# Layer 0's attention spread over eight pipeline steps, with the mask, the gate and the normalise on other engines

## What was changed

The causal mask, as bf16, is added by a second matmul with the identity into the scores' bank; maximum and exponential read that bank directly, and there are two of them. The gate is multiplied into the value weights once. GpSimd normalises and adds epsilon. The steps of a tile are 8 apart in place of 5, so that an engine uses mostly what others made a step earlier; the next layer starts one step later. The fills on GpSimd move from ahead of the loop to steps 4, 6, 8 and 10, the bias split goes from step 2 to one operation in each of steps 18 to 23, and GpSimd's six quantising operations come every second step from 15.

```diff
@@ -143,6 +143,8 @@
     def bn_second(self, dve, t):
         C, g = self.core, self.base + t
         dve.wait_ge(C.bn_done, g + 1)
+        if g >= 2:
+            dve.wait_ge(C.xh_done, g - 1)
         self.nc.vector.bn_aggr(C.mv[t % 2][:, :], C.bn[t % 2][:, :]).then_inc(C.mv_done, 1)
 
     def bn_third(self, dve, t):
@@ -160,12 +162,21 @@
         self.nc.gpsimd.tensor_tensor(C.rstd[t % 2][:, :], C.var[t % 2][:, :], minus_half[:, :],
                                      ALU.pow).then_inc(C.rstd_done, 1)
 
-    def ln_norm(self, dve, t):
+    def ln_rstd(self, pool, t, minus_half):
+
         C, g = self.core, self.base + t
-        dve.wait_ge(C.rstd_done, g + 1)
+        pool.wait_ge(C.mv_done, g + 1)
         if g >= 2:
-            dve.wait_ge(C.xtr_done, g - 1)
-        self.nc.vector.tensor_scalar(C.xh[t % 2][:, :], C.x(t), C.mv[t % 2][:, 0:1],
+            pool.wait_ge(C.rstd_done, g - 1)
+        self.nc.gpsimd.tensor_scalar_add(C.var[t % 2][:, :], C.mv[t % 2][:, 1:2], EPS).then_inc(C.var_done, 1)
+        self.ln_pow(pool, t, minus_half)
+
+    def ln_norm(self, eng, t, ops=None):
+        C, g = self.core, self.base + t
+        eng.wait_ge(C.rstd_done, g + 1)
+        if g >= 2:
+            eng.wait_ge(C.xtr_done, g - 1)
+        (ops or self.nc.vector).tensor_scalar(C.xh[t % 2][:, :], C.x(t), C.mv[t % 2][:, 0:1],
                                      C.rstd[t % 2][:, :], ALU.subtract, ALU.mult).then_inc(C.xh_done, 1)
 
...
-        self.ps = core.bank[6]
+        self.ps = core.bank[7]
-    def split_biases(self, dve):
+    def split_biases(self, dve, i):
...
-        dve.wait_ge(self.core.rows_loaded, 16)
-        dve.wait_ge(self.core.made, 1)
-        nc.vector.tensor_copy(bias3[0:1, :], rows[:, :]).then_inc(chain, 1)
-        dve.wait_ge(chain, 1)
-        nc.vector.tensor_tensor(left[:, 0, :], rows[:, :], bias3[0:1, :], ALU.subtract).then_inc(chain, 1)
-        dve.wait_ge(chain, 2)
-        nc.vector.tensor_copy(mid[:, :], left[:, 0, :]).then_inc(chain, 1)
-        dve.wait_ge(chain, 3)
-        nc.vector.tensor_copy(bias3[32:33, :], mid[:, :]).then_inc(chain, 1)
-        nc.vector.tensor_tensor(left[:, 1, :], left[:, 0, :], mid[:, :], ALU.subtract).then_inc(chain, 1)
-        dve.wait_ge(chain, 5)
-        nc.vector.tensor_copy(bias3[64:65, :], left[:, 1, :]).then_inc(chain, 1)
+        if i == 0:
+            dve.wait_ge(self.core.rows_loaded, 16)
+            dve.wait_ge(self.core.made, 1)
+            nc.vector.tensor_copy(bias3[0:1, :], rows[:, :]).then_inc(chain, 1)
+        elif i == 1:
+            dve.wait_ge(chain, 1)
+            nc.vector.tensor_tensor(left[:, 0, :], rows[:, :], bias3[0:1, :], ALU.subtract).then_inc(chain, 1)
+        elif i == 2:
+            dve.wait_ge(chain, 2)
+            nc.vector.tensor_copy(mid[:, :], left[:, 0, :]).then_inc(chain, 1)
+        elif i == 3:
+            dve.wait_ge(chain, 3)
+            nc.vector.tensor_copy(bias3[32:33, :], mid[:, :]).then_inc(chain, 1)
+        elif i == 4:
+            dve.wait_ge(chain, 3)
+            nc.vector.tensor_tensor(left[:, 1, :], left[:, 0, :], mid[:, :], ALU.subtract).then_inc(chain, 1)
+        else:
+            dve.wait_ge(chain, 5)
+            nc.vector.tensor_copy(bias3[64:65, :], left[:, 1, :]).then_inc(chain, 1)
 
     def sums(self, dve):
         dve.wait_ge(self.core.l0_loaded, 16)
@@ -417,24 +436,29 @@
 
 def layer0_attention(core, k, quant, i):
 
-    nc, LAG = core.nc, 5
+
+
+    nc, LAG = core.nc, 8
     S = Stream(core, "a0", i)
     xT = core.xT_att
     qT, V, E, PT = (S.two(n, [P, P]) for n in ("qT", "V", "E", "PT"))
-    nmax, ssum, rinv, coef = (S.two(n, [P, 1]) for n in ("nmax", "ssum", "rinv", "coef"))
-    psX, psO, psQ, psV, psS, psPT = core.bank[:6]
-    q_done, q_copied, v_done, v_copied, s_done, masked, max_done, exp_done, rinv_done, coef_done, \
+    nmax, ssum, rinv = (S.two(n, [P, 1]) for n in ("nmax", "ssum", "rinv"))
+    psX, psO, psQ, psPT, psV = core.psX, core.psO, core.bank[2], core.bank[5], core.bank[6]
+    psS = core.bank[3], core.bank[4]
+    q_done, q_copied, v_done, v_copied, s_done, max_done, exp_done, rinv_done, \
         ptr_done, pt_copied = (S.sem(n) for n in (
-            "q_done", "q_copied", "v_done", "v_copied", "s_done", "masked", "max_done", "exp_done",
-            "rinv_done", "coef_done", "ptr_done", "pt_copied"))
+            "q_done", "q_copied", "v_done", "v_copied", "s_done", "max_done", "exp_done",
+            "rinv_done", "ptr_done", "pt_copied"))
 
     def gpsimd(pool, s):
+        if live(s, 2):
+            S.ln_norm(pool, s - 2, nc.gpsimd)
         if live(s, 1):
             if s == 1:
                 pool.wait_ge(core.made, 1)
-            S.ln_pow(pool, s - 1, k["minus_half"])
-        if 15 <= s < 21:
-            quant.first(pool, s - 15)
+            S.ln_rstd(pool, s - 1, k["minus_half"])
+        if s >= 15 and s % 2 == 1 and s < 27:
+            quant.first(pool, (s - 15) // 2)
 
     def project_q(pe, t, p):
         pe.wait_ge(core.xT_done, t + 1)
@@ -445,17 +469,23 @@
         nc.tensor.matmul(psQ[:, 0:P], k["A0"][:, :], xT[p][:, :], start=True, stop=True).then_inc(q_done, 1)
 
     def project_v(pe, t):
+        if t == 0:
+            pe.wait_ge(core.a0_ready, 2)
+        if t >= 1:
+            pe.wait_ge(v_copied, t)
+        nc.tensor.matmul(psV[:, 0:P], core.ctx(t), k["wv_gated"][:, :], start=True, stop=True).then_inc(v_done, 1)
+
+    def scores(pe, t, p):
         if t % XCHUNK == 0:
             pe.wait_ge(core.ctx_loaded[t // XCHUNK], 16)
-        if t >= 1:
-            pe.wait_ge(v_copied, t)
-        nc.tensor.matmul(psV[:, 0:P], core.ctx(t), k["l0_wv"][:, :], start=True, stop=True).then_inc(v_done, 1)
-
-    def scores(pe, t, p):
+        if t == 0:
+            pe.wait_ge(core.filled, 2)
         pe.wait_ge(q_copied, t + 1)
-        if t >= 1:
-            pe.wait_ge(masked, t)
-        nc.tensor.matmul(psS[:, 0:P], qT[p][:, :], core.ctx(t), start=True, stop=True).then_inc(s_done, 1)
+        if t >= 2:
+            pe.wait_ge(exp_done, t - 1)
+        nc.tensor.matmul(psS[p][:, 0:P], qT[p][:, :], core.ctx(t), start=True, stop=False)
+        nc.tensor.matmul(psS[p][:, 0:P], k["identb"][:, :], k["causal_bf"][:, :], start=False, stop=True)\
+            .then_inc(s_done, 1)
 
     def transpose_p(pe, t, p):
         pe.wait_ge(exp_done, t + 1)
@@ -470,99 +500,74 @@
         nc.tensor.matmul(psO[:, 0:P], PT[p][:, :], V[p][:, :], start=True, stop=True).then_inc(core.o_done, 1)
 
     def tensor(pe, s):
-        q = s % 2
-        if s == 0:
-            pe.wait_ge(core.first_loaded, 16)
         if s == 13:
             quant.total(pe)
-        if live(s, 4):
-            scores(pe, s - 4, q)
+        if live(s, 8):
+            values(pe, s - 8, s % 2)
+        if live(s, 3):
+            S.x_transpose(pe, s - 3, k["ident"])
+        if live(s, 4):
+            project_q(pe, s - 4, s % 2)
         if live(s, 5):
-            transpose_p(pe, s - 5, 1 - q)
-        if live(s, 3):
-            project_q(pe, s - 3, 1 - q)
-        if live(s, 5):
-            values(pe, s - 5, 1 - q)
-        if live(s, 3):
-            project_v(pe, s - 3)
-        if live(s, 2):
-            S.x_transpose(pe, s - 2, k["ident"])
+            scores(pe, s - 5, (s - 5) % 2)
+        if live(s, 7):
+            transpose_p(pe, s - 7, (s - 7) % 2)
+            project_v(pe, s - 7)
 
     def scalar(act, s):
-        q = s % 2
-        if live(s, 5):
-            t, p = s - 5, 1 - q
+        if live(s, 6):
+            t, p = s - 6, s % 2
+            act.wait_ge(max_done, t + 1)
+            if t >= 2:
+                act.wait_ge(ptr_done, t - 1)
+                act.wait_ge(rinv_done, t - 1)
+            nc.scalar.activation(E[p][:, :], psS[p][:, 0:P], ACT.Exp, bias=nmax[p][:, :],
+                                 accum_out=ssum[p][:, :]).then_inc(exp_done, 1)
+        if live(s, 3):
+            t, p = s - 3, (s - 3) % 2
+            act.wait_ge(core.xtr_done, t + 1)
+            if t >= 2:
+                act.wait_ge(q_done, t - 1)
+            nc.scalar.copy(xT[p][:, :], psX[:, 0:P]).then_inc(core.xT_done, 1)
+        if live(s, 4):
+            t, p = s - 4, s % 2
+            act.wait_ge(q_done, t + 1)
+            if t >= 2:
+                act.wait_ge(s_done, t - 1)
+            nc.scalar.copy(qT[p][:, :], psQ[:, 0:P]).then_inc(q_copied, 1)
+        if live(s, 7):
+            t, p = s - 7, (s - 7) % 2
             act.wait_ge(ptr_done, t + 1)
             if t >= 2:
                 act.wait_ge(core.o_done, t - 1)
             nc.scalar.copy(PT[p][:, :], psPT[:, 0:P]).then_inc(pt_copied, 1)
-        if live(s, 3):
-            t, p = s - 3, 1 - q
-            act.wait_ge(q_done, t + 1)
-            if t >= 2:
-                act.wait_ge(s_done, t - 1)
-            nc.scalar.copy(qT[p][:, :], psQ[:, 0:P]).then_inc(q_copied, 1)
-        if live(s, 4):
-            t, p = s - 4, q
-            act.wait_ge(max_done, t + 1)
```

(162 more changed lines are left out.)

## The program it belongs to

```
h = layernorm(x)
q, k, v = h @ w_q, ctx @ w_k, ctx @ w_v
scores = q @ k.T / sqrt(128);  scores = where(causal, scores, -inf)
x = x + tanh(g_xattn[0]) * (softmax(scores) @ v)
...
x = x + tanh(g_ffn[0]) * bitlinear2(silu(conv1d(bitlinear1(layernorm(x)))))
```

## Where the time went without the edit

| | us |
|---|---|
| profiled execution / its span | 1322.78 / 1321.0 |
| busy: TensorE, VectorE, ScalarE, GpSimd | 1275.8, 849.3, 740.3, 324.2 |
| VectorE busy of 60 to 70 us (a steady stretch of the first attention) | 9.02 |
| TensorE, ScalarE, GpSimd busy of 60 to 70 us | 9.26, 7.27, 3.10 |
| granted clock of TensorE, 30-35, 35-40, 40-50, 50-60, 60-70, 80-90 us | 0.93, 0.73, 0.90, 0.76, 1.00, 0.66 |
| GpSimd busy, 40 to 50 us (weight quantising) | 8.03 |
| normalisations begun by VectorE between 40 and 75 us | 16 |
| GpSimd's power for the inverse deviation, mean | 0.556 |
| a GpSimd operation with a scalar on 128x1, mean | 0.196 |

### Its profile

One profiled execution on the slowest core, in us unless ns is written; L12 is line 12 of the kernel. 1 busy time (PEld: TensorE's weight loads), 2 busy tenths in 40 slices (PEclk: granted clock), 3 DMA queues, 4 the chain that ended last, 5 costly groups with the idle time before them and its releaser, 6 DMA issues.

```text
span 1321.0 us, 32958 instructions
## 1 busy us (share of the span) xinstructions
PE 1275.8 (97%) x11620; PEld 895.7 (68%) x11620; DVE 849.3 (64%) x2931; ACT 740.3 (56%) x1836; POOL 324.2 (25%) x457
## 2 busy tenths in 40 slices
PE   6889999999999999999899999999999999999999
PEld 4643332666666666666577677777777788779998
DVE  6877787343443443443788877776678888865554
ACT  4546666556555555555344588887446666652221
POOL 3411120112212221221444422222232222211110
PEclk9889999899999999999999999999999999989999
DMA  9000000000000000000000000000000000000000
GB/s 347 4 1 1 1 1 1 1 2 1 1 1 1 1 1 1 1 1 1 2 1 1 2 2 2 2 2 2 2 2 2 2 2 3 1 2 16 16 18 21
DMA packets 10465, 15.69 MB, mean 12 GB/s; under 512 B 577, under 2 KB 8769, under 8 KB 9922
## 3 DMA queue, kind: packets, MB, share of 16 engines
q1 hardware_dynamic: 10306, 13.61, 3.0%
HBM read 11.51 MB, written 2.10 MB: 10 GB/s over the span
## 4 chain that ended last, share of the span: by engine, by line
PE 89%; issue 5%; POOL 2%; DVE 2%; ACT 1%; DMA 0%; POOLq 0%; DVEq 0%; ACTq 0%
PE ps L851 9%; PE ps L1277 9%; PE ps L860 9%; PE ps L625 7%; PE ps L1290 5%; PE psO L894 5%; PE psO L1306 4%; PE ps L872 4%; PE ps L1261 3%; PE psO L1667 3%; PE psX L177 3%; PE psO L1054 2%; PE ps L1647 2%; PE ps L1649 2%; PE ps L884 2%
## 5 line engine op out<-in xcount | busy, mean ns | idle before, releaser
L160 POOL TENSOR_TENSOR rstd<-var,minus_half 128x1 f32<-128x1 f32 x256 | 142.1, 555 | 488.1 <-DVE var L153 488.0
L797 DVE TENSOR_REDUCE a_rmax<-ps 128x8 f32<-128x512 f32 x64 | 44.3, 692 | 222.3 <-PE ps L872 222.3
L839 POOL TENSOR_TENSOR E<-E,a_rinv 128x512 f32<-128x512 f32 x64 | 66.6, 1062 | 314.5 <-DVE a_rinv L975 314.5
L851 PE MATMUL ps<-context,AT 128*128 128x128 f32 x1024 | 128.5, 285 | 0.6 <-ACT T L920 0.5
L851 PEld LDWEIGHTS ps<-context,AT 128*128 128x128 f32 x1024 | 121.5, 195 | 7.0 <-issue 5.1
L1277 PE MATMUL ps<-Kg,Qj 128*64 128x256 f32 x1024 | 124.6, 385 | 0.4 <-DVE E L804 0.2
L168 DVE TENSOR_SCALAR xh<-residual,mv,rstd 128x128 f32<-128x128 f32 x256 | 91.7, 358 | 47.2 <-POOL rstd L160 43.8
L860 PE MATMUL ps<-B,context 128*64 128x512 f32 x512 | 120.1, 605 | 0.0
L1375 ACT COPY PT<-ps 128x512 f32<-128x512 f32 x128 | 68.8, 590 | 84.0 <-PE ps L1290 84.0
L920 ACT COPY T<-ps 128x512 f32<-128x512 f32 x128 | 75.0, 587 | 55.8 <-PE ps L851 55.8
L625 PE MATMUL ps<-WJ,f_xpad 128*64 128x512 f32 x384 | 104.4, 626 | 0.0
(11 more groups left out here) (212 smaller groups left out, 2858.9 us busy)
## 6 DMA issues: line engine op xcount, KB each, us to landing
pack_others<-in_others SPq DMA_DIRECT2D x1, 3485.0 KB, 18.6
residual<-in_x SPq DMA_DIRECT2D x8, 256.0 KB, 6.6
context<-in_ctxT SPq DMA_DIRECT2D x8, 256.0 KB, 6.5
pack_l_att<-in_l_att SPq DMA_DIRECT2D x1, 2048.0 KB, 10.8
out_x<-residual SPq DMA_DIRECT2D x16, 128.0 KB, 1.8
pack_l_ffn<-in_l_ffn SPq DMA_DIRECT2D x1, 1280.0 KB, 9.2
pack_first<-in_first SPq DMA_DIRECT2D x1, 324.0 KB, 2.8
row_biases<-in_row_biases SPq DMA_DIRECT2D x1, 3.0 KB
```

The lines of the kernel that those rows point to most:

```text
L160: self.nc.gpsimd.tensor_tensor(C.rstd[t % 2][:, :], C.var[t % 2][:, :], minus_half[:, :], ALU.pow).then_inc(C.rstd_done, 1)
L797: nc.vector.tensor_reduce(nmax[p][:, 8 * hf:8 * hf + 8], psS[hf][:, :].rearrange("p (h k) -> p h k", k=SEQ), AX.X, ALU.max).then_inc(max_d ...
L851: last = nc.tensor.matmul(psM[j % 2][:, h * P:(h + 1) * P], k["AT"][:, 4 * j + h, :], core.ctx(t), start=True, stop=True)
```

## Expected

No engine was full in the first attention; the copy of V would close the step's loop. Steady steps 3 us and start 3 to 4 us gained, extra step 1 to 2 us lost: about 5 us saved, 1317 us (1308 to 1325).

## Timing with the edit

The kernel needs nearly the same time, 0.39% more.

The changed kernel takes 1326.77 us (median of 17 runs, 1323.03 to 1332.01) against 1321.54 us before (17 runs, 1317.51 to 1323.84): ratio 1.0039, 95% interval 1.0025 to 1.0053. It is slower by about 5 us. The profiled execution took 1323.37 us, near the fastest of its 17, with a span of 1321.6 us and a mean granted clock of 0.992; the one shown of before took 1322.78 us at 0.987. The two pages are therefore read for the shape of the work, and the medians for the size of the difference.

The account below looks back on a forecast made before the run.

Parts of the forecast that it names:

- VectorE has most of the work, and four of its operations leave the step: First attention's steady step, 1.87 us: VectorE has most work; mask add, normalise, epsilon add and gate product leave it.
- The copy of V closes the new loop at 1.72 us, the loop through the residual comes out alike, and 0.15 us a step over some 20 steps saves 3 us: First attention's undisturbed steps: next values need V's copy, about 1.72 us; VectorE's residual loop alike; 3 us saved.
- The start gains 3 to 4 us, net of what the spread fills give back: First attention's start: TensorE's waits of 4.2 us behind memsets and 2.9 us behind bias split move; 3 to 4 us gained.
- GpSimd's step is 1.45 us, within the step: GpSimd in the first attention: normalise 0.61 us, power 0.56 us, epsilon add about 0.2 us; some 1.45 us with gaps.
- The quantising costs as much as before: Weight quantising on GpSimd: twelve steps of about 2.2 us, excess 5 us, as large as before between 40 and 60 us.
- The extra step before the next layer costs 1 to 2 us: Passage from the first attention to the next layer: one extra step, a loss of 1 to 2 us.
- The named danger, GpSimd's normalise delaying every step,: Slower case, 1331 us, chance 0.14: GpSimd's normalise under load delays every step by 0.4 us and quantising steps pay in full.

## Review

### Why the prediction was wrong

The forecast was 1317 us, about 5 us saved, between 1308 and 1325; 1326.77 us against 1321.54 before is 5 us lost, outside the range and on the other side.

**Main cause.** In the relaid step TensorE's first work is the values, the product of P, the softmax weights, with V. They wait for three things made late in the step before: ScalarE's copy of V, its copy of the transposed P, and the residual, VectorE's add of the last product to x, which frees the bank that the values write. The whole of TensorE's step lies in that loop. At TensorE's high level (granted clock 1.00 in 60 to 80 us, a pair of matmuls 0.39 us) the loop takes 1.87 us, exactly the step of the kernel before, so the VectorE work taken out buys nothing; at its low level (a pair 0.63 us) it takes 2.98 us. Putting the transpose of P, the V projection and their copies early in the step, and the residual ahead of the maximum, made these 1.76 and 2.35 us, and the kernel went from 1326.77 to 1320.96 us, level with before (ratio 1.0002, interval 0.9992 to 1.0011).

The traces show only a part of these 5.8 us: with the orders changed, the profiled execution reaches the feed-forward's first residual at 101.26 us, the changed kernel at 103.22. The rest lies in executions without a trace: the changed kernel's took 1323.0 to 1332.0 us, those with the orders changed 1320.5 to 1323.3. At like granted clock, 0.985 to 0.987, they took 1324.9 to 1332.0 and 1320.5 to 1323.3.

**A second cause, shown in part,** is GpSimd's constant fills in the loop. With them put back ahead of it alone, the first eight steps took 18.55 in place of 21.18 us and the kernel 1323.74 us; but that interval (1.0010 to 1.0029) overlaps the changed kernel's (1.0025 to 1.0053), and at the feed-forward's first residual the lead was gone. The new orders and the moved fills were not run together.

In the two profiled executions, changed against before, the start gains 3.2 us, the next eight steps lose 5.7, the ten with the quantising 0.8, the next eleven 1.8, the passage into the feed-forward gains 2.5 and the rest of the kernel 2.0: 0.6 us lost in all.

Step by step:

- *VectorE has most of the work, and four of its operations leave the step.* This names the fullest engine and not the loop. What set the 1.87 us of the kernel before was a round trip: epsilon on VectorE, power on GpSimd, normalise back on VectorE, which starts 0.04 us after the power ends. VectorE's own work from the normalise to the end of the epsilon add is 1.20 us of it (62.26 to 63.46 us), so less work there would have shortened that loop; but the new layout closes another. Moving the normalise alone to GpSimd in the kernel before cut the step to 1.58 us and the kernel to 1314.21 us. The change does contain this move, and loses its gain elsewhere.
- *The copy of V closes the new loop at 1.72 us, the loop through the residual comes out alike, and 0.15 us a step over some 20 steps saves 3 us.* This is the step that failed. The loops are the right ones, but mis-sized: the residual's measured 1.87 us, from the values at 70.69 to those at 72.56 us; with the residual moved alone, the copies closed it at 1.81. So the 3 us were nothing. And the sum was made at one clock only: the same loop at the low level, 1.1 us a step longer, was not priced, though the stretches of the trace before showed a granted clock of 0.66 to 0.93.
- *The start gains 3 to 4 us, net of what the spread fills give back.* This term failed too. The first maximum came 3.2 us earlier, but the next eight steps took 21.2 us in place of 15.5. The fills of step 10 hold GpSimd 2.6 us ahead of a normalise, and TensorE's pairs were at 0.63 us until 24 us (in the kernel before 0.58 at 20.24 us is the last long one).
- *GpSimd's step is 1.45 us, within the step.* The normalise took 0.81 us undisturbed and 0.84 on the mean, not 0.61, a figure read from a row of another operation, and the round is 1.76 us. That is the floor of the new layout, seen bare only once the order was changed. It did not set the pace of the undisturbed steps as changed.
- *The quantising costs as much as before.* From tile 8 to 18 the steps took 26.8 us (26.0 before): nearly right. The next eleven tiles took 1.8 us longer (22.83 against 21.04); the last parts of the quantising and of the bias split now fall there, which is the likely reason, not tested alone.
- *The extra step before the next layer costs 1 to 2 us.* It does not show: from the maximum of tile 29 to the feed-forward's first residual it is 20.0 us, against 22.6 before, where TensorE's granted clock was 0.66 in 80 to 90 us.
- *The named danger, GpSimd's normalise delaying every step,* was the wrong one: put back on VectorE alone, it left the changed kernel at 1327.56 us, and the same move made by itself in the kernel before is faster.

What stays open: the share of the lower clock in the median. Five of the 17 runs of the changed kernel were granted 0.992 and took 1323.0 to 1323.5 us; of 40 runs of the kernel before, taken beside the experiments, two were granted 0.992 and took 1317.74 and 1317.97 us. At like clock the loss is thus still 5 us. But the changed kernel also had runs down to 0.979 (1330.5 us), and the 40 of before none under 0.986. Why some executions keep the level and others lose it was not found out. Open, too, is what keeps the run with the orders changed 6.8 us above the kernel before with the normalise moved alone.

### What to carry to other kernels

In a software pipeline, first find the loop: follow from one work to the same work one step later, across engines, through every buffer that must be free, and add it up at both of TensorE's levels. Taking work from the fullest engine helps only if that work lies in the loop; spreading a chain over more steps is no cure when the last work of a step feeds the first of the next, so order each engine's step so that what the next step needs first is made first. Fill constants where an engine is idle anyway, ahead of the loop, not between two links of a chain: here that shortened the first eight steps by 2.6 us, though the gain in the whole was not clear of noise.

### What the runs showed of the hardware that was not expected

- The granted clock reads 1.00 from the start, but the matmuls run at the low level's length: a pair takes 0.63 us at 22.33 us, as it does at 33.17 us in the run with the normalise back on VectorE, where 0.50 is granted. The durations, not the clock's column, show the start. The Trainium skill, "TensorE: Matmul & The Clock Gate", Part 1, says that "the default state is throttled, and activity releases the throttle"; the durations of this case agree with it.
- The normalise of 128x128 takes 0.35 us on VectorE and 0.81 us on GpSimd, 2.3 times as long. The Trainium skill, "GPSIMD Engine Reference", section 4.1, gives elementwise work to VectorE, with GpSimd about half as fast for two tensor inputs and near line rate for one; for this operation, one tensor and two scalars a partition, the trace shows the larger ratio. That did not decide: off VectorE's round trip, the slower normalise made the kernel 6.6 us faster.
- Work side by side on VectorE and GpSimd stretched on both: VectorE's cast of 1x768 took 1.01 us at 52.19 us, with GpSimd busy from 52.09 us on, and 0.55 us in the kernel before (at 10.56 us, with GpSimd idle); GpSimd's normalise took 1.50 us at 57.92 us, beside a VectorE subtraction of 1x768, and 0.81 us undisturbed. The reason was not tested, and not every such pair was longer: a subtraction at 50.30 us took 0.94 us, as before.
